# A two-layer feature-interaction kernel: slots and bank owners laid out anew, three W2 low parts made ahead of the first bank

### What is the reference?

```python
def _cin_layer(x0, xk, W, b):
    out = jnp.einsum('bhd,bmd,shm->bsd', xk, x0, W) + b[None, :, None]
    return jax.nn.relu(out)
e = jnp.stack([tbl_0[ids[:, 0]], ..., tbl_38[ids[:, 38]]], axis=1)   # 512 x 39 x 16
x1 = _cin_layer(e, e, W1, b1)        # W1: 128 x 39 x 39
x2 = _cin_layer(e, x1, W2, b2)       # W2: 128 x 128 x 39
z = jnp.concatenate([x1.sum(axis=-1), x2.sum(axis=-1)], axis=-1)
h = jnp.concatenate([z, dense_ctx], axis=1)
h = jnp.maximum(h @ W_top1 + b_top1, 0.0)
h = jnp.maximum(h @ W_top2 + b_top2, 0.0)
y = h @ W_top3
```

### What was edited?

The owners of tiles 1 to 7 are laid out anew: 38 banks stay with VectorE and 42 with ScalarE, and every tile keeps its count. The slots of tile preparation, of layer 1, of x1's steps, folds, x2 steps and sums move by a few. VectorE's low parts of W2 chunks 1 and 2, until now in slots -1 and 0, go to slot -2, beside that of chunk 0, so ahead of the low part of the first x1. ScalarE's high part of chunk 2 goes from slot -1 to -2, ahead of the high part of the first x1. GpSimd's list is written on one line and stays the same.

```diff
--- before.py
+++ after.py
@@ -71,7 +71,7 @@
 BANKS = -(-M // FIELDS_IN_BANK)
 SHORT = BANKS * FIELDS_IN_BANK - M
 BANK = FIELDS_IN_BANK * S
-OWNERS = ["VVSSVSSVSV", "VSVSSSSVVV", "SSSVVSSVVS", "SVSVSVSSVS", "SVVVSSSVSV", "VSSSVVSVSV", "VSVSVSSSVV", "SVSVVSVSVS"]
+OWNERS = ["VVSSVSSVSV", "SSVVSVSVSV", "SSVSSVVSSV", "SVVSSVSSVS", "VVSVSVSVSS", "SVVVSSVVSS", "VVSSVSSSVV", "SVVSSSVVVS"]
 LAST_IN_FOLD = 1
 RING = {"V": 3, "S": 3}
 X2_RING = 4
@@ -80,12 +80,11 @@
 W2_AFTER_W1 = None
 W2_AFTER = {1: 0, 2: 1}
 
-POOL_FIRST = [("rows", 0), ("rows", 1), ("rows", 2), ("rows", 3),
-              ("w2", 3), ("w2", 4), ("rows", 4)]
-
-W2_LOW_AT = {0: -2, 1: -1, 2: 0}
-
-W2_HIGH_AT = {0: -2, 1: -2, 2: -1, 3: 0, 4: 1}
+POOL_FIRST = [("rows", 0), ("rows", 1), ("rows", 2), ("rows", 3), ("w2", 3), ("w2", 4), ("rows", 4)]
+
+W2_LOW_AT = {0: -2, 1: -2, 2: -2}
+
+W2_HIGH_AT = {0: -2, 1: -2, 2: -2, 3: 0, 4: 1}
 
 
 
@@ -96,17 +95,17 @@
 
 
 BEFORE, SPLIT = -1, -2
-PREPARED_AT = {2: {"x0": [2], "product": [3], "turn": [6, 9], "high": [3, 4], "low": [4, 7]}, 3: {"x0": [3], "product": [6], "turn": [11, 14], "high": [7, 12], "low": [9, 11]}, 4: {"x0": [13], "product": [13], "turn": [18, 24], "high": [17, 21], "low": [19, 22]}, 5: {"x0": [22], "product": [23], "turn": [27, 31], "high": [26, 32], "low": [26, 31]}, 6: {"x0": [29], "product": [32], "turn": [36, 39], "high": [34, 37], "low": [34, 39]}, 7: {"x0": [38], "product": [40], "turn": [45, 50], "high": [45, 48], "low": [45, 46]}}
-
-LAYER1_AT = {1: [16, 16, 16, 16, 18], 2: [32, 34, 34, 35, 35], 3: [50, 51, 51, 52, 52]}
-X1_AT = {1: 16, 2: 36, 3: 50}
-X1_LO_AT = {1: 15, 2: 36, 3: 52}
-X1_COPY_AT = {0: 13, 1: 20, 2: 39, 3: 58}
-P1_AT = [39, 54, 56, 65]
-
-FOLD_AT = [14, 30, 33, 47, 60, 68, 74]
-RELU_AT = [18, 37, 38, 51, 69, 75, 76]
-SUM_AT = [24, 45, 47, 74, 75, 78, 79]
+PREPARED_AT = {2: {"x0": [0], "product": [4], "turn": [4, 9], "high": [5, 7], "low": [4, 7]}, 3: {"x0": [3], "product": [7], "turn": [12, 15], "high": [9, 13], "low": [8, 10]}, 4: {"x0": [13], "product": [14], "turn": [19, 24], "high": [17, 24], "low": [16, 25]}, 5: {"x0": [20], "product": [25], "turn": [29, 33], "high": [28, 32], "low": [28, 31]}, 6: {"x0": [32], "product": [33], "turn": [36, 39], "high": [35, 37], "low": [36, 39]}, 7: {"x0": [40], "product": [40], "turn": [45, 49], "high": [44, 48], "low": [43, 50]}}
+
+LAYER1_AT = {1: [15, 16, 16, 16, 16], 2: [33, 34, 34, 35, 35], 3: [50, 51, 51, 51, 52]}
+X1_AT = {1: 16, 2: 34, 3: 51}
+X1_LO_AT = {1: 14, 2: 35, 3: 54}
+X1_COPY_AT = {0: 7, 1: 20, 2: 39, 3: 58}
+P1_AT = [39, 51, 71, 72]
+
+FOLD_AT = [15, 29, 36, 51, 53, 65, 74]
+RELU_AT = [20, 33, 37, 56, 69, 74, 77]
+SUM_AT = [28, 47, 49, 66, 76, 77, 79]
 H1_AT = 79
 H1_FIRST, H1_AFTER = [2], [3]
 
```

### What does the profiler show before the change?

How to read it: one execution, slowest core, us unless ns; L and a number is a source line. 1 busy time by engine, 2 the same in 40 slices (tenths; PEclk the granted TensorE clock), 3 DMA queues, 4 the chain that set the end, 5 groups by cost and what they waited for, 6 DMA issues and landing times.

```text
span 107.0 us, 1682 instructions; the slowest of 8 cores (103.7 to 107.0 us)
## 1 busy us (share of the span) xinstructions
PE 96.1 (90%) x496; PEld 78.1 (73%) x496; DVE 81.7 (76%) x237; ACT 63.9 (60%) x208; POOL 69.8 (65%) x52
## 2 busy tenths in 40 slices
PE   4999865789587899999999999888999999999993
PEld 3778553568364788887789868668888787888991
DVE  3006346779999899799999999995999999796111
ACT  3103030589266897669993499955399799592120
POOL 0078777004997899899899736965905948988000
PEclk9999999999999999999999999999999999999999
DMA  0981162880000000000000008500000000000000
GB/s 16 256 265 45 7 194 16 271 319 0 0 3 12 6 3 0 6 0 0 6 6 0 3 4 253 157 0 6 0 0 3 3 0 0 0 0 0 6 0 0
DMA packets 3101, 4.99 MB, mean 47 GB/s; under 512 B 963, under 2 KB 1923, under 8 KB 3092
## 3 DMA queue, kind: packets, MB, share of 16 engines
q1 hardware_dynamic: 2164, 3.80, 11.5%
q10 hardware_dynamic: 288, 0.92, 2.9%
q0 software_dynamic: 640, 0.17, 2.0%
HBM read 4.88 MB, written 0.00 MB: 46 GB/s over the span
## 4 chain that ended last, share of the span: by engine, by line
PE 35%; POOL 33%; DVE 14%; issue 7%; DMA 7%; ACT 2%; POOLq 0%; DVEq 0%
POOL gathered L377 12%; POOL pool_sum L398 12%; PE y_banks_S L548 10%; PE y_banks_V L548 10%; POOL w_lo L296 5%; DVE accs L874 4%; PE x_bank L485 4%; DMA idx_in<-idx 4%; POOL sums L398 4%; DVE prod L782 3%; DMA gathered<-table,row_idx 3%; DVE prod L791 2%; PE turn_bank L451 2%; ACT w_hi L654 2%; PE x_bank L585 2%
## 5 line engine op out<-in xcount | busy, mean ns | idle before, releaser
L713 ACT ACTIVATE scaled<-y_banks_S,x 128x128 f32<-128x128 f32 x164 | 45.6, 410 | 3.0 <-PE y_banks_S L548 2.1
L874 DVE SCALAR_TENSOR_TENSOR accs<-y_banks_V,x,accs 128x128 f32<-128x128 f32 x115 | 31.7, 340 | 0.1
L377 POOL DMA_INDIRECT gathered<-table,row_idx x20 | 21.6, 1082 | 4.9 <-issue 4.0
L398 POOL TENSOR_TENSOR pool_sum<-scaled 128x1024 f32<-128x1024 f32 (+1 forms) x8 | 18.2, 2271 | 8.9 <-ACT scaled L713 8.7
L548 PE MATMUL y_banks_S<-w_hi,x_hi 128*128 128x512 f32 (+1 forms) x42 | 17.5, 416 | 0.4 <-ACT scaled L713 0.4
L548 PE MATMUL y_banks_V<-w_hi,x_hi 128*128 128x512 f32 (+1 forms) x38 | 15.4, 406 | 1.3 <-DVE accs L874 0.8
L548 PE MATMUL y_banks_S<-w_hi,x_lo 128*128 128x512 f32 (+1 forms) x42 | 16.6, 394 | 0.0
L548 PE MATMUL y_banks_S<-w_lo,x_hi 128*128 128x512 f32 (+1 forms) x42 | 16.5, 394 | 0.0
L398 POOL TENSOR_TENSOR pool_sum<-pool_sum,scaled 128x512 f32<-128x512 f32 (+1 forms) x9 | 13.8, 1534 | 3.1 <-ACT scaled L713 2.1
L596 PE MATMUL x_bank<-warm 128*128 128x512 f32 x48 | 14.0, 454 | 1.5 <-DVE warm L878 1.5
L548 PE MATMUL y_banks_V<-w_hi,x_lo 128*128 128x512 f32 (+1 forms) x38 | 14.7, 387 | 0.0
(11 more groups left out here) (80 smaller groups left out, 134.2 us busy)
## 6 DMA issues: line engine op xcount, KB each, us to landing
w_f<-w_t SPq DMA_DIRECT2D x4, 512.0 KB, 5.8
wt<-w_top SPq DMA_DIRECT2D x2, 512.0 KB
w_sum<-w_a ACTq DMA_DIRECT2D x1, 448.0 KB
w_other<-w_b ACTq DMA_DIRECT2D x1, 448.0 KB
w_f<-w_t SPq DMA_DIRECT2D x1, 448.0 KB
gathered<-table,row_idx POOLq DMA_INDIRECT x20, 5.4
consts_sb<-consts SPq DMA_DIRECT2D x1, 132.0 KB, 6.2
wt_ctx<-w_top SPq DMA_DIRECT2D x1, 32.0 KB
```

The source lines that it names most:

```text
L377: nc.gpsimd.indirect_dma_start(out=gathered[:, n, :], out_offset=None, in_=table, in_offset=bass.IndirectOffsetOnAxis(ap=row_idx[:, n:n + ...
L398: nc.gpsimd.tensor_tensor(to, one, other, ALU.add).then_inc(pool_step, 1)
L713: last = nc.scalar.activation(to[:, f * S:(f + 1) * S], y_bank["S"][n % RING["S"]][:, f * S:(f + 1) * S], ACT.Copy, scale=x0[:, t, first + ...
L874: nc.vector.scalar_tensor_tensor(out=to, in0=y, scalar=x, in1=b2_rows if start else acc, op0=ALU.mult, op1=ALU.add).then_inc(acc_done, 1)
```

### What were the times without the change?

| | busy us | share of the span |
|---|---|---|
| TensorE matmuls (PE) | 96.1 | 90% |
| VectorE (DVE) | 81.7 | 76% |
| GpSimd (POOL) | 69.8 | 65% |
| ScalarE (ACT) | 63.9 | 60% |
| spans of the 8 cores | 103.7 to 107.0 | |
| granted TensorE clock, all cores | 1.000 of full speed | |

### Did it help?

New time over old: 1.028, so slower.

The kernel after the change takes 113.75 us (median of 4 runs, 112.75 to 114.23), the kernel before, beside it, 111.37 us; the ratio is 1.028, 95% interval 1.015 to 1.042. It is slower by 2.4 us in the medians, by about 3 us (1.5% to 4.2%) by the ratio.

The account below looks back on a forecast made before the run. TensorE's own work was taken to bound the kernel from about 23.5 us on. The terms +1.8 - 0.4 - 1.2 - 0.5 = -0.3 us gave 111.1 us, range 109.5 to 112.6 us.

Parts of the forecast that it names:

- counter-case: Layer 2's first banks: later waits do not shrink; 1.8 us, less 0.3 us, reaches the end; slower by over 0.5%: 0.29.
- 0.5 us of gain: Ahead of 69.86 us: new owners and slots remove half to two thirds of the 0.84 us wait for accumulations.
- bank 0 would wait about 1.8 us for the low x1: Bank 0's last pass: low x1 ends at 25.72 instead of 23.94 us, so TensorE loses about 1.8 us.
- the waits behind it would shrink by 1.6 us: Between 27 and 35 us: 0.4 of 1.18 us ahead of tile 2's turn goes, nearly all 1.20 us after it.
- VectorE stands where it stood: Behind bank 0: VectorE's queue loses nothing and gains the 0.56 us in which it waited for the high x1.
- 0.2 us would be left: At 35 us: about +0.2 us remains of bank 0's loss after the later waits shrink.
- 0.8 us of wait ahead of it: Ahead of tile 2's turn: of the 1.18 us wait, 0.4 us was expected to go.
- TensorE's work bounds the kernel between 40 and 60 us: TensorE is busy without a break there, so whatever it loses outside that stretch is time at the end.
- the end: The tail (last bank, sums, head) was expected to keep its length.

### Why was the prediction wrong?

It said 111.1 us, 0.3 us less than before; measured were 113.75 us. It had 112.6 us as the upper bound, below its own counter-case of 112.9 us.

**The main cause: the owners of tile 4 bring TensorE to VectorE's full ring two banks earlier, and the longer wait there halves its clock.** The product of tile 7 stands in slot 40, and its last step, 24 columns, is held up about 2.3 us while GpSimd adds (67.59 + 2.34 = 69.93 us against GpSimd's 67.36 + 2.53 = 69.89 us). VectorE owns 3 banks in the ring. With the old owners SVVVSSSVSV it falls to bank 7 of the tile to reuse the bank that this backlog holds; with the new VVSVSVSVSS to bank 5. Two banks of TensorE's work (six matmuls that start 0.23 us apart) are 1.4 us, and 0.84 + 1.4 is the 2.2 us that was measured, on all 8 cores. Then the granted clock fell to 0.50 on six of the 8: those took 12.5 us for the tile, the two others 11.0 us; before the change it was 10.2 us. So the longer wait is worth 0.8 us and the fall 1.5 us. With the owners of this one tile put back and all else new, the wait was 0.7 us, tile 4 took 9.9 us and the kernel 111.13 us, beside 110.55 us of the kernel before on that chip. The prediction expected 0.5 us of gain here: it read that the product could be held up again, but never laid the order of owners against the ring of 3.

**The second cause: the new slots of W2's high and low parts, ahead of the first low x1.** The prediction said that bank 0 would wait about 1.8 us for the low x1, that the waits behind it would shrink by 1.6 us because TensorE arrives later while VectorE stands where it stood, and that 0.2 us would be left. Measured was +1.75 us from layer 1's last matmul to tile 2. The wait in bank 0 was 1.07 to 1.50 us on seven of 8 cores, and the two waits behind tile 2's turn (0.42 and 0.91 us before) went, as forecast. Three things failed.

- *VectorE stands where it stood.* Its product of tile 2 began where it had begun, 5.4 to 5.7 us behind layer 1's last matmul on those seven cores (5.4 before). But its first step, 546 columns, took 1.9 to 2.4 us in place of 0.8 us, because GpSimd was already in its second low part of W2: in the new order GpSimd started its low parts sooner and was done 7.0 to 7.3 us behind that matmul, not 8.5 us. So the turn of tile 2 came at 7.7 to 7.9 us in place of 6.3 us. With W2's slots alone put back the step took 0.8 us and the turn came at 6.3 to 6.4 us again; with W2's slots alone changed in the kernel before, the step took 1.3 to 2.9 us on seven of 8 cores. Low and high parts were always moved together, so which of the two slots does it is not shown.
- *The clock.* TensorE waited in bank 0 and, within 5 us, again ahead of the turn. On three cores the clock fell behind the first wait. On two of these it was back at about the time of the turn; the second wait was then 0.6 to 0.8 us, and the stretch took 23.0 to 23.1 us, no more than on three cores that kept the clock when extra matmuls filled the first wait. On the third it stayed low for about 6 us, past the turn, and on four more it fell behind a second wait of 2.2 to 2.3 us: on these five the stretch took 24.6 to 24.8 us. The eighth core, whose clock was low at the end of layer 1 and full from there on, waited 0.3 us in bank 0 and took 21.5 us. So the waits are worth 0.9 us here, and the fall 1.5 us more where it comes behind the turn.
- *The high part of chunk 2.* Ahead of the first high x1 it puts off bank 0 by 0.3 us; the prediction had no term for it.

With W2's slots alone changed in the kernel before, the same stretch took 0.8 us more, and the kernel 1.008 (1.001 to 1.014) times as long.

**The turn of tile 2.** The prediction expected 0.8 us of wait ahead of it; measured were 0.6 to 2.3 us. Moving it to slot 4 takes two banks of cover from a product that comes no sooner, and with W2's slots put back the same wait was 2.5 us. The prediction's strongest counter-case named this hold-up, with 112.9 us, and was the nearer to the truth; but it left out tile 4, where more was lost, so its number is near partly by chance.

**What held.** TensorE's work bounds the kernel between 40 and 60 us; tiles 2 and 3 were 0.3 us shorter with the new slots; the end took 9.6 us on seven of 8 cores, as before (11.2 us on the eighth, whose clock fell there).

**How far this is shown.** With W2's slots, tile 4's owners and tile 2's slots put back, the kernel took 110.23 us, 0.992 (0.987 to 0.998) of before, and the mean span of a core was 105.9 us in both: the remaining new layout costs nothing. With the owners of tile 4 alone put back that mean is 106.9 us, with W2's slots alone put back 108.5 us, in the kernel after 109.1 and 109.5 us. Open are two things. With W2's slots alone put back the time, 113.99 us, was no lower than that of the kernel after, as only cores 4 to 7 became faster and the slowest core is mostly one of the others; why those gained nothing in the timed executions no trace shows. And the same wait of 2.2 us drops the clock on some cores and not on others; what decides it is not shown.

### What carries over to other kernels?

When owners or slots of a ring are moved, find the long instruction of the consumer first (here a product held up 2.3 us), count which bank of the producer first needs a buffer behind it, and keep that bank as late as the old layout had it. Do not price a wait of TensorE by its length alone: ask what the clock did after the nearest such wait in a trace, whether several short waits are being gathered into one, and whether the work behind the wait has slack, as a fall with another wait behind it cost nothing here. When work moves on one engine, follow the others too: GpSimd, whose list stayed the same, started up to 0.8 us sooner, and its work fell onto a product of VectorE. Moving work ahead on an engine without slack only moves the wait, and it should land where TensorE has other work to do.

### What did the runs show of the hardware?

- The clock fell to half after waits of 2.2 us in tile 4 on six of 8 cores, though all 8 had the same wait. In the first stretch it fell on seven: on three right behind bank 0 (waits of 0.6 to 1.0 us ahead of it and of 1.1 to 1.5 us in it), on four behind a further wait of 2.2 to 2.3 us. In the kernel before, waits of 0.4 to 1.4 us in layer 2, and one of 2.19 us ahead of it, left it at 1.000 on all. With W2's slots put back, waits of 2.5 us dropped it on four cores and left it full on three: the length of one wait does not settle it. A fall cost 1.5 us in tile 4 (12.5 against 11.0 us), where TensorE has no slack, and nothing ahead of a further wait (23.0 to 23.1 us with it and without it). In tile 4, 8 matmuls whose result nobody reads kept the clock whole (11.02 us mean). The Trainium skill, page "TensorE: Matmul & The Clock Gate", section "HAM oscillation — how this bites in real kernels", says that a kernel's waits can throttle TensorE again, so that the work behind them starts at the low clock; these rows agree.
- A VectorE multiplication of 24 columns took 0.17 us alone and 2.34 us when GpSimd had started an addition just ahead of it, and both ended within 0.04 us. One of 546 columns took 0.83 us when it began 0.21 us ahead of GpSimd's instruction, and 2.19 us when it began 0.77 us behind one. The Trainium skill, page "SBUF — State Buffer", section "SBUF: two separate sides", says that VectorE with two SBUF inputs and GpSimd share a pair of ports which one of them holds for its whole instruction; the trace agrees.
